# Weighted sums in 32-column tiles, a bf16 reciprocal in three parts, one Newton chain, and a rewritten drain of the mixing stage

**Profiler page.** The page is one execution under the profiler, slowest core; times in us unless marked ns, Lnnn a source line. Parts: engine busy times, 40 slices in busy tenths (PEclk is TensorE's granted clock), DMA queues, the critical chain, the costliest instruction groups (busy, mean ns, idle before and its releaser), DMA issues.

```text
span 1797.6 us, 43279 instructions
## 1 busy us (share of the span) xinstructions
PE 1662.6 (92%) x12768; PEld 1244.2 (69%) x12768; DVE 1351.6 (75%) x4113; ACT 890.3 (50%) x2003; POOL 996.8 (55%) x1779
## 2 busy tenths in 40 slices
PE   3999999999999999967999999999999998669996
PEld 2677777777777777645788888888888886435553
DVE  6788888888888888654567777777777775648886
ACT  2666666666666666513444444444444443124443
POOL 6777777777777777732222333333333333227777
PEclk8999999999999999978999999999999999689998
DMA  1011111111111111100011000000000003334441
GB/s 41 11 36 46 53 53 53 53 53 53 53 53 53 53 53 54 61 20 28 13 59 61 33 31 31 30 29 29 31 33 30 24 25 123 118 116 127 139 131 40
DMA packets 78239, 95.76 MB, mean 53 GB/s; under 512 B 7046, under 2 KB 62995, under 8 KB 78160
## 3 DMA queue, kind: packets, MB, share of 16 engines
q1 hardware_dynamic: 70992, 77.91, 13.8%
q0 software_dynamic: 7168, 16.87, 2.6%
HBM read 53.14 MB, written 43.69 MB: 54 GB/s over the span
## 4 chain that ended last, share of the span: by engine, by line
PE 47%; DVE 3%; issue 2%; POOL 2%; ACT 1%; DMA 0%; DVEq 0%; POOLq 0%; SPq 0%; ACTq 0%
PE main L1243 7%; PE main L1245 6%; PE main L1252 6%; PE main L1431 4%; PE main L1269 3%; PE yp L1402 3%; PE xi L1219 3%; PE main L1386 2%; PE main L1389 2%; PE main L1387 2%; PE main L1290 2%; PE route L1445 1%; PE turn L1212 1%; PE xi L1445 1%; PE yp L1453 1%
## 5 line engine op out<-in xcount | busy, mean ns | idle before, releaser
L653 ACT ACTIVATE wgu<-score 128x384 f32<-128x384 f32 x512 | 223.2, 489 | 104.6 <-PE score L476 103.2
L1243 PE MATMUL main<-hT_high,h_high 128*128 128x512 f32 x512 | 221.1, 432 | 0.9 <-ACT hT_high L1503 0.9
L321 POOL TENSOR_SCALAR_AFFINE_SELECT wgu<-wgu 128x512 f32<-128x512 f32 x256 | 166.2, 654 | 75.6 <-ACT wgu L653 62.8
L1245 PE MATMUL main<-hT_high,h_low 128*128 128x512 f32 x512 | 201.3, 393 | 0.0
L498 PE MATMUL outp<-wgu 128*64 128x256 f32 (+1 forms) x2048 | 197.3, 335 | 3.2 <-POOL wgu L321 2.3
L498 PEld LDWEIGHTS outp<-wgu 128*64 128x64 f32 x2048 | 128.8, 138 | 61.4 <-issue 22.0
L1252 PE MATMUL main<-hT_low,h_high 128*128 128x512 f32 x512 | 138.3, 391 | 0.1
L1843 DVE SCALAR_TENSOR_TENSOR th<-th,main 128x512 f32<-128x512 f32 x64 | 43.8, 685 | 113.9 <-ACT th L1570 113.9
L534 PE MATMUL back<-wout,wgu 128*128 128x128 f32 x1024 | 127.6, 279 | 0.0
L1219 PEld LDWEIGHTS xi<-state,wh_sb 128*128 128x128 f32 x512 | 93.7, 196 | 41.0 <-ACT state L1480 24.1
L1202 POOL DMA_INDIRECT out<-res,idx x96 | 96.9, 1010 | 44.1 <-issue 40.9
(11 more groups left out here) (272 smaller groups left out, 4368.1 us busy)
## 6 DMA issues: line engine op xcount, KB each, us to landing
sorted_d<-row_buf SPq DMA_DIRECT2D x26, 772.0 KB, 3.6
xg<-sorted_d SPq DMA_DIRECT2D x48, 386.0 KB
wgu<-in_gate_up SPq DMA_DIRECT2D x4, 2048.0 KB, 8.6
xa<-in_x SPq DMA_DIRECT2D x32, 128.0 KB, 3.5
xr<-in_x SPq DMA_DIRECT2D x32, 128.0 KB, 3.2
x_d<-x SPq DMA_DIRECT2D x32, 128.0 KB, 1.9
x1c<-x_d SPq DMA_DIRECT2D x16, 256.0 KB, 2.8
x1v<-x_d SPq DMA_DIRECT2D x16, 256.0 KB, 2.9
```

Source lines behind the costliest of these rows:

```text
L321: pool.affine_select(out=blocks, in_=blocks, compare_op=ALU.is_ge, fill=0.0, base=0, pattern=[[0, 4], [1, P]], channel_multiplier=-1).then ...
L653: act.activation(prob[:, h // 2 % (RING // 2), :, h % 2, :], score[h % BANKS][:, 0:SC].rearrange("p (c q) -> p c q", q=P), ACT.Exp).then_i ...
L1243: pe.matmul(main[m % 2][:, :], w[0][:, k, m * P:(m + 1) * P], src[0][:, k, :], start=(k == 0), stop=False)
L1245: pe.matmul(main[m % 2][:, :], w[1][:, k, m * P:(m + 1) * P], src[0][:, k, :], start=False, stop=False)
```

**Timings so far.**

| what | value |
|---|---|
| three runs | 1799.98, 1793.86, 1799.51 us, median 1799.51 |
| the profiled execution | 1799.34 us, span 1797.6 us |
| TensorE matmuls busy | 1662.6 us (92%), 12768 instructions |
| VectorE, ScalarE, GpSimd busy | 1351.6, 890.3, 996.8 us |
| mean granted TensorE clock | 0.968 |
| 1480 to 1520 us | TensorE busy 35.11 us, granted clock 1.00 |
| 1520 to 1560 us | TensorE busy 26.53 us, granted clock 0.57 |
| 1560 to 1797 us | TensorE busy 188.73 us, granted clock 0.92 |

**Computes.**

```python
# attention, d_head 4, d_value 64
Q = _normalize((x @ W_q.T).reshape(b, t, N_HEADS, D_HEAD))
K = _normalize((x @ W_k.T).reshape(b, t, N_HEADS, D_HEAD))
V = (x @ W_v.T).reshape(b, t, N_HEADS, D_VALUE)
Qn = _normalize(jnp.einsum('bthd,hde->bthe', Q, W_nudge))
scores = jnp.einsum('bqhd,bkhd->bhqk', Qn, K) * SCALE
...
scores = scores + k_bonus.transpose(0, 2, 1)[:, :, None, :]
attn = jax.nn.softmax(jnp.where(causal[None, None], -jnp.inf, scores), axis=-1)
out = jnp.einsum('bhqk,bkhv->bqhv', attn, V).reshape(b, t, N_HEADS * D_VALUE)
return out @ W_out.T
...
# recurrence: h_new = jnp.tanh(xt + h @ Wh.T + bh), 256 steps
# experts
shared_out = _swiglu(x, shared_gate_w, shared_up_w, shared_down_w)
logits = x @ gate_w
topk_ids = jnp.argmax(logits, axis=-1)
scores = jax.nn.sigmoid(jnp.max(logits, axis=-1))[:, None]
order = jnp.argsort(topk_ids)
g = _grouped_mm((x * scores)[order], routed_gate_w, tokens_per_expert)
...
```

**Change tried.** The weighted sums are computed in tiles of 32 columns, each head's 64 values in two halves. The reciprocal of the totals, before held as two fp32r parts, is held in three bf16 parts, each in its own rows. The Newton chains for the two normalisations (64 and 32 columns) become one of 96 columns; it runs where the first one ran, and the scaled q is formed later in the step. The last three of the mixing stage's five emptying steps become one stretch, `drain`, with its own order on every engine, with the last rounds' logits and shared expert in other PSUM banks or at other points, and with matmuls of no use (`keep_busy`).

```diff
# attention, TensorE
 for p in (2 * g, 2 * g + 1):
     for k in range(2):
-        for i in range(2):
-            h = 2 * p + i
-            m = pe.matmul(outp[DV * i:DV * (i + 1), p % 2, k * P:T], val[par][:, k, h, :],
+        for j in range(GH):
+            h, v = 2 * p + j // 2, AUG * (j % 2)
+            m = pe.matmul(outp[AUG * j:AUG * (j + 1), p % 2, k * P:T], val[par][:, k, h, v:v + AUG],
                           weights(h, k), start=(k == 0), stop=(k == 1),
-                          tile_position=(0, DV * i), skip_group_check=True)
+                          tile_position=(0, AUG * j), skip_group_check=True)
...
 m = pe.matmul(spread[:, i, :], back_to_r[:, 2 * g + i].rearrange("p i d -> p (i d)"),
-              rec_both[:], start=True, stop=True)
+              rec_parts[:], start=True, stop=True)
# attention, VectorE
 dve.tensor_copy(rec_high[:], rec[:]).then_inc(s["rec_high"], 1)
-dve.scalar_tensor_tensor(out=rec_both[:], in0=rec_high[:].bitcast(F32), scalar=low_sel[:, 0:1],
-                         in1=rec[:], op0=ALU.mult, op1=ALU.add).then_inc(s["rec_both"], 1)
+dve.scalar_tensor_tensor(out=rec_rest[:], in0=rec_high[:], scalar=rest_sel[:, 0:1], in1=rec[:],
+                         op0=ALU.mult, op1=ALU.add).then_inc(s["rec_rest"], 1)
+dve.tensor_copy(rec_mid[:], rec_rest[:]).then_inc(s["rec_mid"], 1)
+dve.scalar_tensor_tensor(out=rec_parts[:], in0=rec_mid[:], scalar=low_sel[:, 0:1], in1=rec_rest[:],
+                         op0=ALU.mult, op1=ALU.add).then_inc(s["rec_parts"], 1)
...
 def step(b, f, n, m, z, y, par):
     if f is not None:
-        rsqrt(ssg2, r2, nt2, nu2, "rsq2", f, 0.25)
-        dve.tensor_tensor(q5[:, :, :, 0:DH], qraw[:], r2[3][:]..., ALU.mult).then_inc(s["q4"], 1)
+        dve.wait_ge(s["ssg2"], f + 1)
     reciprocal(z)
...
-    if n is not None:
-        rsqrt(ssg1, r1, nt1, nu1, "rsq1", n, 0.5)
+    roots(n, f)
     normalise(z, par, 0)
...
     normalise(z, par, 1)
+    if f is not None:
+        dve.scalar_tensor_tensor(out=q5[:, :, :, 0:DH], in0=qraw[:], scalar=0.5, in1=root[3][:, FIRST:]...,
+                                 op0=ALU.mult, op1=ALU.mult).then_inc(s["q4"], 1)
# mixing, all engines
-    for k in range(NC, NC + 5):
+    for k in range(NC, NC + 2):
         step(*row(k, k % 2))
+    drain(NC - 3, NC - 2, NC - 1)
# mixing, TensorE
+def keep_busy(n, bank):
+    for _ in range(n):
+        pe.matmul(bank[:, :], w1_part[0][:, 0:P], w1_part[0][:, :], start=True, stop=True)
+
+def drain(n2, n1, n0):
+    rnn = recurrence(n0)
+    ...
+    keep_busy(5, turn)
+    wait(pe, s["xn3"], n0 + 1)
+    turn4(xn3[:], "p_xn3T")
+    recurrence_in(n0)
+    ...
+    rnn(STEPS)
+    wait(pe, s["xn4T"], n1 + 1)
+    state_turn(n0)
+    wait(pe, s["sh_out"], n2 + 1)
+    shared(n1, 0)
+    shared(n1, 1, 0)
+    keep_busy(10, xi)
+    shared_down(n1, lambda: None)
+    wait(pe, s["xn4"], n0 + 1)
+    wait(pe, s["hs"], n0 + 1)
+    turn4(xn4[:], "p_xn4T")
+    wait(pe, s["pos"], n2 + 1)
+    logits(n0, route)
+    wait(pe, s["sh_out"], n1 + 1)
+    shared(n0, 0)
+    ranks(n0, route)
+    shared(n0, 1, 0)
+    keep_busy(4, xi)
+    shared_down(n0, lambda: None)
+    keep_busy(36, xi)
# mixing, VectorE
+def drain(n2, n1, n0):
+    e, o = n1 % 2, n0 % 2
+    sums(n0)
+    residual(n0, o)
+    recurrence_norm(n0, o)
+    shared(n2, 0)
+    choose(n2, route)
+    state_stats(n1)
+    gated(n2, o)
+    third_sum(n1, e)
+    shared(n2, 1, 0)
+    third_norm(n1, e)
+    turn_pages(n2, o, route)
+    place(n2, o, route)
+    choose(n1, yp)
+    gated(n1, e)
+    turn_pages(n1, e, yp)
+    state_stats(n0)
+    shared(n1, 0)
+    third_sum(n0, o)
+    shared(n1, 1, 0)
+    third_norm(n0, o)
+    place(n1, e, yp)
+    choose(n0, route)
+    gated(n0, o)
+    shared(n0, 0)
+    shared(n0, 1, 0)
+    turn_pages(n0, o, route)
+    place(n0, o, route)
```

More of the change, by code:

```diff
@@ L130, in attention_layer @@
         ss1 = sb("ss1", [P, TT * 2 * HEADS])
[L131 to L134, removed]
+        sums = sb("sums", [P, TT * 3 * HEADS])
+        root = [sb(f"root_{i}", [P, TT * 3 * HEADS]) for i in range(4)]
+        root_t = sb("root_t", [P, TT * 3 * HEADS])
+        root_u = sb("root_u", [P, TT * 3 * HEADS])
         qkn = sb("qkn", [P, TT, 2 * HEADS, DH])
@@ L737, in stats, with roots @@
                     dve.bn_aggr(mv_ya[:, half, i, :], stat[:, i, :]).then_inc(s["mv_" + name], 1)
-            def rsqrt(ssg, r, nt, nu, name, n, half):
+            FIRST = TT * 2 * HEADS
+            def roots(n, f):
+                if n is None and f is None:
+                    return
+                k = n if n is not None else f + 1
+                cols = slice(0 if n is not None else FIRST, FIRST + TT * HEADS if f is not None else FIRST)
                 def did(ins):
                     did.c += 1
-                    ins.then_inc(s[name], 1)
-                    dve.wait_ge(s[name], RSQ * n + did.c)
+                    ins.then_inc(s["roots"], 1)
+                    dve.wait_ge(s["roots"], RSQ * k + did.c)
                 did.c = 0
-                did(dve.tensor_scalar(r[0][:].bitcast(I32), ssg[:].bitcast(I32), -0.5, float(MAGIC),
+                x, u, v = (w[:, cols] for w in (sums, root_t, root_u))
+                did(dve.tensor_scalar(root[0][:, cols].bitcast(I32), x.bitcast(I32), -0.5, float(MAGIC),
                                       ALU.mult, ALU.add))
[L748 to L751, removed]
+                for i in range(3):
+                    r = root[i][:, cols]
+                    did(dve.tensor_tensor(u, x, r, ALU.mult))
+                    did(dve.scalar_tensor_tensor(out=v, in0=u, scalar=-0.5, in1=r, op0=ALU.mult, op1=ALU.mult))
+                    did(dve.scalar_tensor_tensor(out=root[i + 1][:, cols], in0=v, scalar=1.5, in1=r, op0=ALU.add,
                                                  op1=ALU.mult))
-                    did(dve.scalar_tensor_tensor(out=r[k + 1][:], in0=nu[:], scalar=3 * w, in1=r[k][:],
-                                                 op0=ALU.add, op1=ALU.mult))
             def constants():
@@ L1092, in step @@
                     gate_up_weights(8 * (p - 4))
[L1093 to L1101, removed]
+            def drain(n2, n1, n0):
+                residual_rows(n0)
+                sp.wait_ge(s["p_y"], NC)
+                gate_up_weights(E // 2)
+                gate_up_weights(E // 2 + 8)
+                for e in range(0, E, 8):
+                    sp.dma_start(wd[:, e:e + 8], down[e:e + 8].rearrange("e (c p) d -> p e c d", p=P))\
+                      .then_inc(s["wd"], 16)
+            rounds(sp, step, drain)
             def load(j, r):
@@ L1187, in step @@
                     rstd("f", p)
-            rounds(pool, step)
+            def drain(n2, n1, n0):
+                rstd("y", n0)
+                rstd("x", n0)
+                scatter(n2 - 1, n2 % 2, 0, CT)
+                rstd("h", n1)
+                rstd("e", n1)
+                scatter(n2, n1 % 2, 0, CT)
+                rstd("h", n0)
+                rstd("e", n0)
+                scatter(n1, n0 % 2, 0, CT)
+                scatter(n0, n1 % 2, 0, CT)
+            rounds(pool, step, drain)
             def slots(m, r, g):
@@ L1232, in rnn, with shared @@
                                 rnn_step(v, t)
+                return rnn
+            def shared(q, m, b=2):
+                if m == 0:
+                    wait(pe, s["h1"], HC * (min(q + 4, NC) if isinstance(q, int) else q + 4))
+                wait(pe, s["shid"], IC * q + m if b == 2 else IC * (q - 1) + m + 1)
+                if isinstance(q, int) and q == 0 and m == 0:
+                    pe.wait_ge(s["wsh"], 32)
+                for k, (bank, done) in enumerate(((main[b], "p_sg"), (main[b + 1], "p_su"))):
+                    o = k * I + m * P
+                    pe.matmul(bank[:, :], sgu[:, o:o + P], xn4T[:], start=True, stop=True).then_inc(s[done], 1)
@@ new lines, in logits, with shared_down @@
+            def logits(q, bank):
+                wait(pe, s["xn4T"], q + 1)
+                for k in range(CT):
+                    m_ = pe.matmul(bank[:, k * E:(k + 1) * E], xn4T[:, k * P:(k + 1) * P], gate_sb[:],
+                                   start=True, stop=True)
+                m_.then_inc(s["p_logit"], 1)
+            def shared_down(q, between):
+                wait(pe, s["shid"], IC * (q + 1))
+                for k in range(CT):
+                    for m in range(IC):
+                        m_ = pe.matmul(main[2][:, k * P:(k + 1) * P], shid[:, m, k * P:(k + 1) * P], sd[:, m, :],
+                                       start=(m == 0), stop=(m == IC - 1))
+                    if k < CT - 1:
+                        between()
+                m_.then_inc(s["p_sd"], 1)
@@ new lines, in recurrence_in, with ranks @@
+            def recurrence_in(v):
+                wait(pe, s["xn3T"], v + 1)
+                wait(pe, s["step"], STEPS * v)
+                pe.matmul(xi[:, :], wi_sb[:], xn3T[:], start=True, stop=False,
```

(139 more changed lines are left out.)

467 lines of the change are left out of this document (198 added, 269 removed).

**Estimate beforehand.** TensorE, busy 335.47 of 340 us, was taken to set the pace in attention. From 1799.5 us, 25 us for attention and 15 us for the mixing stage's drain were subtracted: about 1760 us, range 1742 to 1780 us.

**After the run.** The kernel now needs 1.5% less time.

| | before | after |
|---|---|---|
| median | 1798.41 us (four runs, 1793.86 to 1799.98) | 1770.16 us (four runs, 1767.35 to 1771.21) |
| ratio | 1 | 0.9845, 95% interval 0.9827 to 0.9862 |
| span of the profiled execution | 1797.6 us | 1769.4 us |
| TensorE matmuls busy | 1662.6 us, 12768 instructions | 1639.8 us, 14871 instructions |
| VectorE busy | 1351.6 us | 1318.6 us |

The changed kernel is faster by 1.55%, 28 us. The two traces, cut at the same instructions, say where (us; "recurrence matmul" is the first input matmul of a chunk's recurrence, one per chunk; the last turn of the state is cut at its last matmul). The last column is the first experiment's kernel, attention changed and the drain as before. The mixing stage's first matmul starts at 814.11 us in the kernel before, so attention ends near 800 us there, and not at about 830 us.

A forecast was written before the change was run, and what follows sets the result against it.

The forecast's parts named there:

- The sums and totals cost 0.16 us a slot: Attention's weighted sums and totals: 32-column tiles everywhere spare one shape change, 0.16 us x 4 groups x 32 batches, 20 us.
- The bf16 spread gives 0.06 us at each of 128 places: Attention's two spread matmuls: lighter bf16 weights give back some 0.06 us of 0.34 us, 8 us over 128.
- Together 28 us, of which 25 count: Attention stage: the saved shape changes and the lighter spread weights give 28 us together, of which 25 were counted.
- The shorter Newton chain and the longer chain of the reciprocal cancel in VectorE's slack: Attention, VectorE: ten Newton operations instead of twenty and two more for the reciprocal's parts cancel in its slack.
- The tail from the last turn of the state to the load of sorted rows: Mixing stage's drain: norms first, one router round less in the tail and spare matmuls bring 43.75 us to 31 us.
- Five us less for the sixteen recurrence steps: Mixing stage's drain: the sixteen recurrence steps ahead of the tail take 5 us less.
- Two us less for the first experts: After the drain: the first experts run at a full clock and take 2 us less.
- Each narrow weight load might be serial: Attention's weighted sums: serial loads make a group 2.9 instead of 1.45 us, kernel about 1945 us; chance of slower 0.03.
- The drain's three terms: Mixing stage's drain: shorter tail, 5 us from recurrence steps, 2 us from first experts; given as 18 us, 15 counted.

The follow-up runs named there:

- the first experiment: The changed attention stage put ahead of the old mixing stage with its old drain, against the changed kernel: 1778.22 us, ratio 0.9886.

**Why the forecast time held, and which of its steps were wrong.**

The main cause of the measured 28 us is TensorE's time in the attention stage, where it was busy 335 of 340 us and set the pace of 32 steps. With the sums alone back in 64-column tiles the kernel took 1785.99 us instead of 1770.16, and with the spread's operands alone back in fp32r 1779.66 us. The new drain adds 8 us: with the old one the kernel took 1778.22 us. A slower loop in the mixing stage takes 7.8 us back. The time was forecast at 1760 us, with a range of 1742 to 1780 us.

- *The sums and totals cost 0.16 us a slot of matmuls side by side plus 0.15 to 0.17 us at every change of tile shape, and one of these changes goes: 20 us.* Right in the mechanism and nearly in the size. The three starts were 1.45 and 0.79 us apart and are now 1.33 and 0.76 us apart, 0.15 us a group. A slot takes 216 or 109 ns in either width, with its two or four matmuls 7 ns apart, so twice the instructions cost nothing. Of the 0.15 us, 0.10 us are the pause between the last sums and the first total, which is gone, and the rest are shorter first slots of sums and totals. Undoing the tiles alone costs 0.60 us a step and 15.8 us of the median. The Trainium skill, page "TensorEngine Tiling (Array Packing)", section "Key Properties", says that a change of the tiling mode drains TensorE, and that different tiles can load weights and multiply in parallel. The trace agrees with both, with the pause of 0.10 us and the starts 7 ns apart.
- *The bf16 spread gives 0.06 us at each of 128 places, 8 us.* The direction was right and the size was a guess. It gives 0.11 us (0.34 to 0.23 us) at three groups of four, where a weight load of 189 ns became one of 107 ns. It gives nothing at the fourth, whose spread stood at 0.23 us already because its first load ran behind a long matmul. That is 0.32 us a step, and with the operands back in fp32r the kernel took 9.5 us more.
- *Together 28 us, of which 25 count.* Attention ended 26.1 us earlier in the trace, and 28 to 32 us earlier in four other traces with the same attention stage.
- *The shorter Newton chain and the longer chain of the reciprocal cancel in VectorE's slack.* Right for their run time, as far as a remainder shows it: tiles and spread, 0.60 and 0.32 us, explain the whole shortening of a step, 23.22 to 22.28 and 22.33 us in turn. Wrong as the whole account of VectorE, and this is the first step that failed. The prediction counted only instructions that run in attention and put what fewer of them do to the code behind at nothing. VectorE's program ahead of the mixing loop got 60 instructions shorter. That loop, 352 instructions of VectorE that the change didn't touch, then started at instruction 1173 instead of 1233, and its instructions were fetched again in each iteration. VectorE stood 1.7 to 2.0 us at each of three backward turns and the kernel lost 2.5 to 2.7 us there. With 60 idle instructions ahead, the fetches and gaps were gone and the loop took 354.60 us, against 362.33 us without and 354.53 us in the kernel before. The kernel as a whole then took 1767.43 us, as in its trace those instructions themselves delayed the stage's start by nearly as much as the loop gained.
- *The tail from the last turn of the state to the load of sorted rows falls from 43.75 to 31 us, by a better order and spare matmuls.* Nearly in size: it fell to 33.67 us. The term was sized 2.7 us too high. The order gave it: 10.4 us of the shared expert's matmuls, which in the kernel before stood in the chain of waits up to the first expert matmul, are no longer in it. The spare matmuls gave nothing there: without them the stretch up to the first expert matmul took 37.27 us, with them 37.15 us.
- *Five us less for the sixteen recurrence steps.* Wrong, the second step that failed. The stretch from the 16th recurrence matmul to the last turn of the state went from 24.78 to 25.44 us, and the granted clock in it from 0.57 to 0.58. TensorE stood 4.50 us in the middle, waiting for the shared expert's hidden values from VectorE, which had waited 2.8 us for the indirect writes of an earlier chunk's rows. The last of those took 6.83 us to land while 8 MB of expert weights were being loaded; the last such write of the kernel, without that load beside it, took 2.62 us. With the weights loaded later that wait of VectorE was gone, the stretch took 22.91 us and the whole drain 3.9 us less. That GpSimd issues these writes too late doesn't account for the wait, as they were issued at the same point of the work; GpSimd's issuing is what comes next on the chain once they land sooner.
- *Two us less for the first experts, at a full clock.* Too large: the experts took 199.99 instead of 200.44 us. The granted clock in the 40 us ahead of them did rise with the spare matmuls (0.76 without, 0.88 with), but the kernel without them took 1770.64 us, no different from 1770.16.
- *Each narrow weight load might be serial: 1945 us.* It wasn't: four of them start 7 ns apart.

The drain's three terms, 12.75, 5 and 2 us, add up to 19.75 us, not to the 18 us that the prediction gives; 15 us were counted. They were 10.7 us in the trace and 8 us in the median, and 7.8 us were lost where nothing was looked for. The measured time lies 10 us above the forecast. Without the loss in the loop it would have been near 1762 us, but that closeness is in part luck: two of the drain's three terms gave next to nothing, and they were offset by counting only 15 us of the drain and by attention's giving more than the 25 us counted.

**What to carry to other kernels.**

Where TensorE has no idle time, read the starts of its groups, not the durations: what lies between the columns' time and the distance of the starts is the price of changes of tile shape and of weight loads that nothing hides, and here it was had back even with twice the instructions. When instructions go from one engine, look at that engine's loops further down too: a backward turn that was free can become a fetch, and the profile shows it as "issue" idle time at the loop's first instruction together with packets of the instruction queue. Before filling TensorE for its clock in a drain, see whose chain it is; here the order of the work gave 10 us, a later start of a large load another 3.9 us, and the filling nothing that the median shows.

**What the runs showed of the hardware.**

- The refetching loop was the surprise. A backward turn of VectorE cost no time at all or 1.7 to 2.0 us for the same 352 instructions, by a shift of 60 instructions ahead of them. In 210 us of the loop the trace holds 10 instruction packets of 8 KB where the turn costs time and none where it doesn't. The Trainium skill, page "Runtime: NRT & Kernel Launch", section "Instruction fetch mechanics", says that most engines hold two blocks of 256 instructions and that a taken branch to a target outside them must wait for a fetch. By that rule a loop of 352 instructions fits at some starting points and not at others. The trace agrees, with no idle time where the loop starts at instruction 1233 and 1.7 to 2.0 us where it starts at 1173; no run here shows where the blocks' borders lie.
- 120 more satisfied waits, 60 instructions of VectorE, delayed the stage's start by 6 to 7 us in the traced execution, 0.1 us for each instruction (TensorE's longest wait went from 13.6 to 19.8 us). A wait that never waits isn't free where its engine is on the chain.
- A change from 64-column to 32-column tiles cost TensorE a pause of 0.10 us and a slightly longer first slot behind it. The slots themselves took the same time with two matmuls as with four.
- A spread of two fp32r matmuls cost 0.23 us where its first weight load ran beside a long matmul and 0.32 to 0.35 us at the other three places. In bf16 it was 0.22 to 0.23 us everywhere.
- The last of four indirect row writes landed after 6.83 us while 8 MB of weights were being loaded, and after 2.62 us without that load.
